# A GNN kernel on one core: the bias of a product added by VectorE instead of spread by TensorE

**Trace summary.** How to read it: one execution, slowest core, us unless ns; L and a number is a source line. 1 busy time by engine, 2 the same in 40 slices (tenths; PEclk the granted TensorE clock), 3 DMA queues, 4 the chain that set the end, 5 groups by cost and what they waited for, 6 DMA issues and landing times. The chain is left out here.

```text
span 4632.1 us, 83785 instructions
## 1 busy us (share of the span) xinstructions
PE 3098.6 (67%) x16592; PEld 2364.6 (51%) x16592; DVE 3265.7 (71%) x12830; ACT 2412.5 (52%) x5694; POOL 3019.4 (65%) x2748
## 2 busy tenths in 40 slices
PE   4688855555554888886455439999999677743432
PEld 3477743222222566564334328888888555532321
DVE  6799956666665899999344437777777599955554
ACT  5799851111110677776454536666666444444444
POOL 0044447777776566666677757777777466467777
PEclk9899985555555777777666769999999899955555
DMA  2199972222321555553333315555555499932221
GB/s 24 40 306 306 308 216 75 76 82 82 82 82 47 155 154 156 154 155 119 65 65 65 70 44 151 156 149 156 153 151 157 148 274 277 249 66 65 66 68 58
DMA packets 819929, 610.48 MB, mean 132 GB/s; under 512 B 364032, under 2 KB 644991, under 8 KB 819828
## 3 DMA queue, kind: packets, MB, share of 16 engines
q1 hardware_dynamic: 744564, 486.61, 37.9%
q0 software_dynamic: 75264, 122.83, 10.0%
HBM read 343.87 MB, written 275.73 MB: 134 GB/s over the span
## 5 line engine op out<-in xcount | busy, mean ns | idle before, releaser
L1327 POOL DMA_INDIRECT F_got<-t_att,F_index x392 | 429.6, 1096 | 138.8 <-issue 106.9
L599 POOL DMA_INDIRECT t_by_dst<-A_prec,A_place x196 | 196.6, 1003 | 455.7 <-DVE A_prec L560 423.8
L1171 PE MATMUL C_psO<-k_w,C_r 128*128 128x128 f32 x3136 | 366.2, 275 | 0.0
L599 POOL DMA_INDIRECT t_by_src<-B_prec,B_place x196 | 204.5, 1043 | 238.3 <-DVE B_prec L560 206.7
L1171 PEld LDWEIGHTS C_psO<-k_w,C_r 128*128 128x128 f32 x3136 | 358.1, 192 | 0.0
L1354 POOL DMA_INDIRECT G_got<-t_x,G_index x196 | 240.6, 1227 | 141.9 <-DVE G_index L1237 94.4
L587 PE MATMUL B_psL<-B_count,B_hot_t 128*128 128x256 f32 x784 | 273.0, 483 | 34.3 <-DVE B_scr L547 34.3
L1327 POOL DMA_INDIRECT J_got<-t_x,J_index x196 | 222.4, 1135 | 106.7 <-issue 56.1
L1327 POOL DMA_INDIRECT F_got<-t_x,F_index x196 | 220.1, 1123 | 76.3 <-issue 58.8
L1517 PE MATMUL F_psZ<-F_bT,k_we 128*128 128x512 f32 x98 | 97.9, 1100 | 256.2 <-ACT F_bT L1478 256.2
L642 POOL DMA_INDIRECT C_prows<-in_factors,C_pindex x196 | 220.4, 1125 | 62.1 <-issue 44.3
(11 more groups left out here) (316 smaller groups left out, 11122.6 us busy)
## 6 DMA issues: line engine op xcount, KB each, us to landing
t_att<-A_o SPq DMA_DIRECT2D x98, 288.0 KB
t_x<-B_xo SPq DMA_DIRECT2D x98, 260.0 KB, 2.1
C_x<-t_x SPq DMA_DIRECT2D x98, 260.0 KB, 2.8
t_x<-C_xo SPq DMA_DIRECT2D x98, 260.0 KB
t_x<-C_xp SPq DMA_DIRECT2D x98, 260.0 KB, 2.5
G_xd<-t_x SPq DMA_DIRECT2D x98, 260.0 KB, 5.0
A_x<-in_x SPq DMA_DIRECT2D x98, 256.0 KB, 5.7
t_gat<-A_o SPq DMA_DIRECT2D x98, 256.0 KB
```

The costliest lines, as they stand in the source:

```text
L599: self.nc.gpsimd.indirect_dma_start(self.table, bass.IndirectOffsetOnAxis(ap=self.place[:, m, j:j + 1], axis=0), self.rec[:, m, j, :], Non ...
L1171: last = nc.tensor.matmul(psO[:, j * P:(j + 1) * P], r[:, b, k, j * P:(j + 1) * P], w["w2"][:, k, :], start=(k == 0), stop=(k == 3))
L1327: nc.gpsimd.indirect_dma_start(self.got[k][:, m, j, :], None, x, bass.IndirectOffsetOnAxis(ap=self.index[:, m, k, j:j + 1], axis=0), bound ...
```

**Starting point.**

| What | Value |
|---|---|
| median of 3 runs | 4606.06 us (4601.33 to 4606.48) |
| profiled execution, its own time | 4634.06 us |
| profiled execution, span | 4632.1 us |
| busy share of the span | PE 67%, PEld 51%, DVE 71%, ACT 52%, POOL 65% |
| mean granted TensorE clock | 0.764 |
| psO products of `mlp` (L1171) | first start 2797.0 us, last 3632.6 us |
| `alone`, product with `wc` (L1187) | 784 instructions, 275 ns median |
| `alone`, spread of the bias (L287) | 98 instructions, 385 ns median |

**Computes.**

```python
# second layer, after the messages are summed into agg
h = (1.0 + eps) * nodes + agg
h = jnp.concatenate([h, g], axis=-1)
h = jax.nn.relu(h @ W1 + b1) @ W2 + b2          # 128 (+128 global) -> 512 -> 128
x = x + h
# third layer, in its last steps
h = jnp.maximum(_layernorm(x, axis=-1), 0.0)    # called variables there
h2 = jnp.concatenate([h, agg], axis=-1)
x = x + h + jax.nn.relu(h2 @ Wc + bc)
```

**Patch.**

`alone` no longer spreads the bias: its four products open and close their own accumulation. VectorE adds the bias `bc` to psQ in a new step `bias3`, which writes to a new SBUF tile `q3` of two buffers and stands where `add3` stood in VectorE's order; `add3` reads `q3` in place of psQ and stands behind `combine`. TensorE's next `alone` waits for `bias3` where it waited for `add3`.

```diff
+        q3 = ph.sb("q3", [P, 2, SLOTS, D])
+        (s_q3,) = ph.step("q3")
...
+            def bias3(g, q, m):
+                b = m % 2
+                done(dve, s_mm2, g)
+                done(dve, s_x3, g, 2)
+                nc.vector.tensor_tensor(q3[:, b], psQ[:, :, :], w["bc"][:, :].unsqueeze(1).to_broadcast([P, SLOTS, D]), ALU.add).then_inc(s_q3, 1)
+
             def add3(g, q, m):
-                done(dve, s_mm2, g)
+                done(dve, s_q3, g)
                 done(dve, s_xh, g)
                 done(dve, s_sd2, g, 2)
                 reused(dve, stored3[m], q * 16)
-                nc.vector.scalar_tensor_tensor(xp[:, m, :, 0:D], psQ[:, :, :], 0.0, xh[:, m], ALU.max, ALU.add).then_inc(s_x3, 1)
+                nc.vector.scalar_tensor_tensor(xp[:, m, :, 0:D], q3[:, m % 2], 0.0, xh[:, m], ALU.max, ALU.add).then_inc(s_x3, 1)
...
-            pipelined(dve, [(pm.indices(dve), 1), (add, 5), (remainder, 2), (add3, 10), (finish, 6), (combine, 1), (offset, 6), (finish3, 11), (stats, 5),
+            pipelined(dve, [(pm.indices(dve), 1), (add, 5), (remainder, 2), (bias3, 10), (finish, 6), (combine, 1), (add3, 10), (offset, 6), (finish3, 11), (stats, 5),
                             (relu, 3), (offset3, 11), (stats3, 10), (aggregate, 5), (aggregate3, 10)], NBLK, 4)
...
             def alone(g, q, m):
                 b = m % 2
                 done(pe, s_h2T, g)
-                done(pe, s_x3, g, 1)
-                biased4(nc, psQ[:, :, :], w["bc_parts"], w["ones"])
+                done(pe, s_q3, g, 1)
                 for j in range(SLOTS):
-                    last = nc.tensor.matmul(psQ[:, j], h2T[:, b, j * P:(j + 1) * P], w["wc"][:, 0, :], start=False, stop=(j == SLOTS - 1))
+                    last = nc.tensor.matmul(psQ[:, j], h2T[:, b, j * P:(j + 1) * P], w["wc"][:, 0, :], start=True, stop=True)
                 last.then_inc(s_mm2, 1)
```

**Predicted.** TensorE was taken to set the pace in the MLP stage; removing the spread saves likeliest 0.35 us per block, 34 us over 98 blocks, with VectorE's added pass hidden in idleness: 4606 - 34 = 4572 us, range 4557 to 4594 us.

**After the run.** New time over old: 0.9951, so close to no change.

| | Before | With the change |
|---|---|---|
| median | 4605.71 us (6 runs, 4600.36 to 4607.79) | 4585.05 us (6 runs, 4570.24 to 4589.25) |
| ratio | | 0.9951, 95% interval 0.9936 to 0.9967 |
| profiled execution, span | 4632.1 us | 4584.6 us |
| PE, DVE, POOL busy | 67%, 71%, 65% | 66%, 74%, 66% |
| psO of `mlp`, first weight load to last product | 2797.0 to 3632.6 us | 2781.0 to 3592.5 us |

The change saves 20.7 us. The two profiled spans differ by 47.5 us, but 16.0 us of that was already there at the first psO product, before anything that was changed. Inside the stage, first to last psO product, it is 835.6 - 811.5 = 24.1 us, near the timed difference; the other 7.4 us of the spans' difference lie after it.

A forecast was written before the change was run, and what follows sets the result against it.

The forecast's parts named there:

- TensorE sets the pace where the change acts: MLP stage: TensorE is busy for all 150 of 150 us, VectorE for 117.02 us; one bias spread per block goes.
- The spread holds TensorE for 0.32 to 0.42 us, likeliest 0.35 us: TensorE's stream, per block: spread's weight load to first psQ load 0.32 us, perhaps part of the gaps; 34 us over 98 blocks.
- gap of 0.16 us ahead of it: TensorE's stream: 0.16 us between the end of the four transposes' loads and the spread's load; part may go too.
- 0.23 us behind the load: TensorE's stream: another gap of 0.23 us after the spread's load, part of which may go too.
- VectorE's two passes cost 0.69 and about 0.72 us, and leave it about 0.7 us idle per turn: VectorE, per block: new psQ addition 0.69 us, old pass 0.68 to about 0.72 us; 0.73 us added against 1.8 us idle.
- The second pass comes behind the combination and so stays off TensorE's path: VectorE's order: new addition takes the old pass's place, near-zero slack before the psT transposes unchanged; second pass follows the combination.
- The way to the other side that was named: VectorE's passes collide with GpSimd's, whose 7.5 us per block passes 8.9 us: about 4630 us; slower by over 0.2% 0.05.

**Why the prediction was right in direction and range, and which steps missed.**

The forecast was 34 us less, 4572 us in a range of 4557 to 4594 us; 20.7 us less was measured, 4585.05 us (ratio 0.9951, 0.9936 to 0.9967). The size is the sum of two errors of opposite sign: the gain on TensorE was sized too small, and a loss on VectorE was not foreseen. That the time fell inside the range is in part luck. Below, each run with a further edit is compared with the kernel before as timed on the same chip, 4610.82 or 4630.57 us.

**TensorE sets the pace where the change acts, and each turn gets shorter by what the spread holds.** Right for the kernel before. With the spread left out and nothing put in its place the kernel took 4559.75 us against 4610.82 us. In the changed kernel TensorE no longer sets the pace of every turn: it was busy for 147.88 of 150 us where it had been busy for all 150.

**The spread holds TensorE for 0.32 to 0.42 us, likeliest 0.35 us.** Mis-sized: it is 0.51 us. The forecast counted the distance from the spread's weight load to the next one (0.32 us) and took almost nothing of the gap of 0.16 us ahead of it. It named 0.23 us behind the load as a further gap, but that lies inside the 0.32 us already. The psQ loads begin 0.52 us after the psT loads where it was 1.04 us, so the gap ahead went with the spread. In 98 turns that is 50 us, and the run without the spread gave 51 us.

**VectorE's two passes cost 0.69 and about 0.72 us, and leave it about 0.7 us idle per turn.** The passes were right (677 and 688 ns). The idleness was not: the wait for psO fell from 103.5 to 16.8 us per 500 us, which leaves 0.3 us per turn. It was not the passes that took the rest: with ScalarE making a cast of two indices that VectorE otherwise makes, and both passes in place, turns took 8.15 us and VectorE was idle for 1.3 us in each. What took it is that cast, which went from 150 to 1248 ns in the mean.

**The second pass comes behind the combination and so stays off TensorE's path.** This step failed, and it is the main cause of what is missing. Everything behind the combination moves later, and the turn itself ends 0.51 us sooner. The next turn's list opens with the cast, which takes 0.15 us alone, and it now comes closer to GpSimd's addition into C_xb: 0.59 us ahead of it in the median, where it was 1.24 us. In 64 of 98 turns the cast was held until 0.03 to 0.05 us after that addition ended. It stands directly ahead of VectorE's addition that takes psO out, so the combination came late and TensorE's loads for the transposes waited: 17.8 us in 500 us against 3.4 us. Turns with a held cast took 8.5 us on average and others a median of 8.15 us. With ScalarE making the cast and all else as in the changed kernel, steady turns took 8.14 to 8.18 us and the time was 0.9916 (0.99 to 0.9933) of the kernel before, 40 us less; the same move without the change gave 0.9996 (0.9987 to 1.0006). Somewhat less than half of TensorE's 50 us was thus lost to the collision: in the stage, 24.1 us were gained with the change and 44.7 us with the cast on ScalarE.

The way to the other side that was named, VectorE's passes stretched by GpSimd's, had the right kind of mechanism and the wrong victim: the two big passes ran at full speed, and an instruction of 0.15 us took the blow. Neither half of the change does it by itself. With the spread left out and no pass added, the cast began 1.24 us ahead of the addition; with the pass added and the spread kept, 0.96 us ahead; in both only 5 of 98 casts took over 0.5 us. With both halves it was 0.59 us. Over the six kernels with the cast on VectorE, all 71 casts that began 0.73 us or less ahead of the addition were held, and none of the 497 that began 0.74 us or more ahead.

The Trainium skill, page SBUF — State Buffer, section "Who interferes with whom", says that a VectorE instruction with two SBUF inputs contends with a GpSimd instruction that reads SBUF, that copies and casts can do so in a two-port mode, where the loser is blocked for the whole of the other's instruction, and that a VectorE instruction with at most one SBUF input outside those modes does not. The traces agree: the cast went from 150 to 1248 ns and a combination of two SBUF tiles took 1.67 us when it began during a GpSimd addition, while VectorE's addition of psO to one SBUF tile took 692 ns in the mean both in the 83 cases that lay wholly inside a GpSimd addition (with the cast on ScalarE) and in the 12 that lay apart from one. The page also says that the one that issues first wins. By the records this does not come out: 61 of the 64 held casts began before the addition (by 0.49 us in the median of the 64) and still lost. An indirect DMA was being issued at GpSimd then, but that issue alone does not hold a cast: over the six kernels 139 casts began during one and took at most 0.33 us, 64 of them with the pass added and the spread kept. Why a cast that begins up to 0.73 us ahead of the addition's record already loses stays open; the record may begin later than the addition's hold on the cast does, which no run here shows.

**What to carry to other kernels.**

Time saved on the engine that sets the pace shifts it against all others, so look at what stands at the end and at the head of the other engines' lists and at which GpSimd instruction will run then; the cost of a collision here followed the length of the other's instruction, not of one's own. A tiny VectorE instruction on SBUF data at the head of a list that TensorE waits for was worth moving to ScalarE here, where GpSimd works with full tiles and the turn had become short; in the kernel before the same move gave nothing (0.9996). The consumer's wait has to be checked too: with the cast at a later place of VectorE's list the kernel before took 62 us more, and the changed kernel came out 69 us above the kernel before, as GpSimd then waited for the cast and its additions met the combination. When a small product is taken out of TensorE's stream, take its price between the weight loads of its neighbours, gaps on both sides included (0.51 us here, of which the rows of before show 0.48 us, where the product's own record shows 0.385 us).

**What the runs showed of the hardware that was not expected.**

A VectorE cast of two f32 per partition to int32 took about 0.15 us alone. In the changed kernel it took 1.1 to 1.97 us beside a GpSimd addition of 1.20 us, and ended 0.03 to 0.05 us after it in 64 of 64 cases. It was held also when it began up to 0.73 us before the addition's record (71 of 71), and not from 0.74 us on (0 of 497). A VectorE addition with one input in PSUM and one in SBUF was not slowed by the same GpSimd instruction (692 ns both wholly inside one and apart from one). A bf16 product of 3 rows by 512 columns between f32 products cost TensorE's stream 0.51 us at a granted clock of 1.00.
